# A two-layer transformer block with adaptive layer norm: layer 0 scored once instead of twice, wider contractions, an fp32 second expert product

## The chip, the cores and the metric

The kernel runs on one core of a Trainium2 chip. A core has a matrix engine (PE, with its weight loads PEld), a vector engine (DVE), an activation engine (ACT), a general engine (POOL) and an engine that here only issues DMAs (SP). The metric is the device time of one execution in microseconds (us); less is better.

## The reference

Eight batches of 512 rows of width 128 pass two layers. Each layer normalises, modulates with a row from a small conditioning matrix, runs attention, and then a feed-forward part; both are added back with a gate. What is computed, cut to what the change touches:

```python
# layer 0 attention: 16 heads of 8, relative positions, no causal mask
content = jnp.einsum('bihd,bjhd->bhij', q + u_bias, k)
pos = _relative_shift(jnp.einsum('bihd,jhd->bhij', q + v_bias, p))
attn = jax.nn.softmax((content + pos) * scale, axis=-1)
head = jnp.einsum('bhij,bjhd->bihd', attn, v)
# layer 0 feed-forward: 2 shared experts and 8 routed ones, top 2 weighted
h = _gelu(jnp.einsum('td,edh->eth', xf, W1) + b1[:, None, :])     # 128 -> 512
y = jnp.einsum('eth,ehd->etd', h, W2) + b2[:, None, :]            # 512 -> 128
# layer 1 attention: 2 x 8 heads of 8, causal, difference of two softmaxes
attn = jax.nn.softmax(scores + causal, axis=-1)
w = attn[:, :, 0] - lam * attn[:, :, 1]
# layer 1 feed-forward: one expert with relu, then a layer norm
```

The relative shift makes the position term of a row three-piece: columns up to the row's own index come from one end of the position table, one column is zero, and the columns beyond it come from the table's other end, with the query of the *next* row. So a 128-wide diagonal block holds entries of both kinds.

## The kernel before, in words

The program has six phases with a barrier between them: setup (0 to 47 us of the profiled execution), proj (47 to 320), heads (layer 0 attention, 320 to 1899), ffn (layer 0 experts and layer 1's projections, to 2747), h1 (layer 1 attention, to 3465) and tail (layer 1's feed-forward, to 3692). Every engine runs its own list of instructions in the order in which the code writes it, and waits on counters. There is no scheduler: what stands in the lists is the order.

*proj* runs over the eight batches as a pipeline of three stages (adaptive norm, norm, projections). Queries, keys and the position queries are split into three bf16 parts (L439, L442), so that products of parts stand in for an fp32 product. `store_stack` (L352 to L354) writes for each of the three tensors six copies of parts ("slots" of 8 rows each, 48 rows) to DRAM by SP: 18 stores a batch. The same SP queue issues the small load of the modulation row, `modv<-mod_d` (L504), for which DVE's next batch waits (L429).

*heads* runs 32 groups of 4 heads. A group's scores are computed twice. Sixteen "max" units (one head, 128 queries; `pe_max`, L883 to L896) give query-major scores in a 512-wide bank and the diagonal block in another bank; DVE takes their row maxima (L1005, L1008), and these are transposed, negated (L1017) and sent by DMA into row 64 of the query operand (`send_max`, L816). Sixteen "exp" units (one head, 128 keys; `pe_exp`, L921 to L937) compute key-major scores with 65-row contractions, in which the sent row subtracts the maximum; ACT exponentiates (L1078, L1081) and PE multiplies with the values (`pe_pv`, L948, and L952 for the diagonal block). Beside it, the position queries of the next group are rotated: PE L866, two DVE products (L997), three POOL sums (L1052, L1056, L1059).

*ffn* takes ten experts a batch. Up: 12 bf16 matmuls of 512 columns (L1538 to L1540). Gelu on ACT (L1489). Then the hidden tensor is split in two bf16 parts on DVE (L1328, L1331) and POOL (L1447), and down is again 12 bf16 matmuls (L1564 to L1566).

*h1* is laid out like heads, without positions: 16 max units (48-row contraction, L1732, and a mask, L1734) and 16 exp units (68 rows, L1753, L1755) per group, a DVE maximum per unit (L1807), an ACT exponential per unit (L1868), and four products with the values (L1765). The maxima of group g+1 are taken beside the exponentials of group g.

*tail* is a pipeline of six stages over the batches, with layer norms whose reciprocal root is a logarithm and an exponential on ACT (L408, L413), each with its own function table.

Of the kernel before, what the change touches and what calls it, by code (L numbers as in the profile page):

```python
# [26 lines left out]
F32 = mybir.dt.float32  # L27
# [5 lines left out]
P = 128  # L33
# [10 lines left out]
KM = 64  # L44
Q_PARTS = (0, 0, 1, 1, 0, 2)
K_PARTS = (0, 1, 0, 1, 2, 0)
# [18 lines left out]
def build(nc, a, out):  # L65
    with ExitStack() as ctx:
# [6 lines left out]
        def dram(name, shape, dt=F32):  # L73
# [3 lines left out]
        qs_d = dram("qs_d", [NG, KC, GH * S], BF16)  # L77
        qv_d = dram("qv_d", [NG, KC, GH * S], BF16)
        ks_d = dram("ks_d", [NG, KC, GH * S], BF16)
# [6 lines left out]
        nm_d = dram("nm_d", [NG, GH, S], BF16)  # L86
        qs1_d = dram("qs1_d", [NG, KC, GH * S], BF16)
        ks1_d = dram("ks1_d", [NG, KC, GH * S], BF16)
# [8 lines left out]
        masks = sb("masks", [P, 4 * P + 2], BF16)  # L97
        mask_t_low, mask_t_up = masks[:, 0:P], masks[:, P:2 * P]
        mask_low, mask_up = masks[:, 2 * P:3 * P], masks[:, 3 * P:4 * P]
        corner_t, corner = masks[:, 4 * P:4 * P + 1], masks[:, 4 * P + 1:4 * P + 2]  # L100
# [5 lines left out]
        rot_cos = sb("rot_cos", [P, S])  # L106
        rot_sin = sb("rot_sin", [P, S])
# [8 lines left out]
        down_hi, down_lo = sb("down_hi", [P, NE + NSH, HC, D], BF16), sb("down_lo", [P, NE + NSH, HC, D], BF16)  # L116
# [23 lines left out]
        bank = [ctx.enter_context(nc.psum_tensor(n, [P, S], F32))  # L140
                for n in ("exp0", "exp1", "expdiag0", "expdiag1", "max0", "max1", "maxdiag", "outsum")]
        exp_bank, expdiag_bank, max_bank = bank[0:2], bank[2:4], bank[4:6]
        maxdiag_bank, out_bank = bank[6], bank[7]
# [3 lines left out]
        def barrier(eng, k):  # L147
# [15 lines left out]
        S_DVE = ["eps", "ones", "bias_u", "bias_v", "bias_sh", "identb", "masks", "pe_hi", "pe_lo", "silu_1p", "silu_r", "silu",  # L163
# [11 lines left out]
        masks_f = sb("masks_f", [P, 4 * P + 2], F32, setup_scope)  # L175
        setup_scope.close()
        const_loads = [(ident[:, :], a["c_ident"]), (masks_f[:, :], a["c_masks"]),
                       (mean_w[:, :], a["c_mean"]), (head_ones[:, :], a["c_headones"]),
                       (head16_mean[:, :], a["c_head16"]), (tie_low[:, :], a["c_tie"]),
                       (ones_row[:, :], a["c_ones"]), (rot_cos[:, :], a["c_cos"]), (rot_sin[:, :], a["c_sin"]),  # L180
# [9 lines left out]
        def setup_sp(sp):  # L190
# [8 lines left out]
            for slot in range(PARTS):  # L199
                for hg in range(HG):  # L200
                    sp.dma_start(ws_d[hg, slot * DH:(slot + 1) * DH].rearrange("d (h k) -> (d h) k", h=GH),
                                 wp_part[K_PARTS[slot]][32 * hg:32 * hg + 32, :]).then_inc(setup_store, 16)
            sp.wait_ge(setup_store, 16 * (2 + PARTS * HG))

        def setup_v(v):
            vec_e = nc.vector
            vec_e.memset(eps_col[:, :], EPS).then_inc(setup_dve, 1)
            vec_e.memset(ones_col[:, :], 1.0).then_inc(setup_dve, 1)
            v.wait_ge(load_const, 16 * len(const_loads))
# [4 lines left out]
            vec_e.tensor_copy(masks[:, :], masks_f[:, :]).then_inc(setup_dve, 1)  # L214
            vec_e.tensor_copy(pe_hi[:, :], pe_f[:, :]).then_inc(setup_dve, 1)
# [97 lines left out]
        qs = [sb(f"qs{i}", [KM + 1, GH, S], BF16, heads_scope) for i in range(2)]  # L313
        ks = [sb(f"ks{i}", [KM + 1, GH, S], BF16, heads_scope) for i in range(2)]
        qvs = [sb(f"qvs{i}", [KC, GH, S], BF16, heads_scope) for i in range(2)]
        wps = [sb(f"wps{i}", [KC, GH, 2 * P], BF16, heads_scope) for i in range(2)]
# [3 lines left out]
        rot_c = [sb(f"rot_c{i}", [P, S], F32, heads_scope) for i in range(2)]  # L320
        rot_s = [sb(f"rot_s{i}", [P, S], F32, heads_scope) for i in range(2)]
        a_full = [sb(f"a_full{i}", [P, S], F32, heads_scope) for i in range(2)]
        prob = [sb(f"prob{i}", [P, GH, S], F32, heads_scope) for i in range(2)]
# [319 lines left out]
        def proj_a(act):  # L643
# [34 lines left out]
            for t in range(PROJ_STAGES - 1):  # L678
                body(*elements(t, PROJ_STAGES))
# [409 lines left out]

# [1238 lines left out]
```

## Time and profile before

| what | value |
| --- | --- |
| runs, us | 3706.76, 3691.94, 3698.53 (median 3698.53) |
| profiled execution: span | 3691.4 us |
| mean granted clock of PE, of full speed | 0.804 |
| PE busy | 3055.5 us, 83% |
| DVE busy | 1931.2 us, 52% |
| ACT busy | 1091.6 us, 30% |
| POOL busy | 917.4 us, 25% |

The profiled execution and the timed runs are separate executions of one program; the median lies 7 us above the span. Busy shares are means over six phases that have different limits, so the stages are read apart further down. "PEclk" is the clock that the matrix engine was granted, as a share of 2.4 GHz; 0.50 is its lower level, 1.2 GHz.

### The profile page before, as it was taken

How to read it: one execution, taken by the hardware profiler on the slowest of the kernel's cores; microseconds unless marked ns; L12 is line 12 of the kernel's file. 1: busy time of each engine (PE TensorE's matmuls, PEld its weight loads, DVE VectorE, ACT ScalarE, POOL GpSimd, SP SyncE). 2: the span in 40 equal slices, each digit the busy share in tenths (PEclk: the TensorE clock that was granted, in tenths of full speed). 3: DMA queues.
4: the chain of work that ended last, by engine and by line, in shares of the span. 5: the costliest groups of instructions: out<-in, count | busy, mean ns of one | idle time of the engine just before them, and what ended most of it. 6: DMA issues, size and time to landing. Idle time of an engine off the chain costs nothing. (4 is left out here: it accounts for less than half of the span.)

```text
span 3691.4 us, 55069 instructions
## 1 busy us (share of the span) xinstructions
PE 3055.5 (83%) x18970; PEld 1401.0 (38%) x18970; DVE 1931.2 (52%) x2921; ACT 1091.6 (30%) x1923; POOL 917.4 (25%) x749
## 2 busy tenths in 40 slices
PE   3543999999999999999967777877839999999666
PEld 1221455555555555555533233333313333333122
DVE  3543344444444444444427888888854444444464
ACT  2220222222222222222224444444412333333344
POOL 2332333333222233333303444444530000000000
PEclk9665899999999999999978889888965555555588
DMA  4432111111111111111101111222112111111121
GB/s 142 148 142 71 25 28 28 28 28 28 25 24 21 28 28 28 28 28 28 25 22 39 61 64 57 70 70 70 67 60 47 41 43 46 40 40 43 49 63 34
DMA packets 113722, 180.45 MB, mean 49 GB/s; under 512 B 21436, under 2 KB 63942, under 8 KB 112262
## 3 DMA queue, kind: packets, MB, share of 16 engines
q1 hardware_dynamic: 113542, 177.70, 17.3%
q8 instruction: 156, 2.56, 0.3%
q14 instruction: 24, 0.20, 0.0%
HBM read 101.32 MB, written 76.20 MB: 48 GB/s over the span
## 5 line engine op out<-in xcount | busy, mean ns | idle before, releaser
L1078 ACT ACTIVATE prob<-exp 128x512 f32<-128x512 f32 x512 | 305.8, 597 | 1256.0 <-PE exp L930 1256.0
L1005 DVE TENSOR_REDUCE row_max<-max 128x1 f32<-128x512 f32 x512 | 354.2, 692 | 509.0 <-PE max L891 508.4
L1052 POOL TENSOR_TENSOR a_full<-rot_c,rot_s 128x512 f32<-128x512 f32 x128 | 162.1, 1266 | 1080.6 <-DVE rot_s L997 1080.6
L1868 ACT ACTIVATE prob_h<-exp 128x256 f32<-128x256 f32 (+3 forms) x512 | 218.0, 438 | 517.9 <-PE exp L1755 517.8
L1564 PE MATMUL max<-hid_hi,down_hi 128*128 128x512 bf16 x320 | 149.2, 466 | 139.9 <-POOL hid_lo L1447 139.6
L1807 DVE TENSOR_REDUCE row_max<-max 128x1 f32<-128x384 f32 (+1 forms) x256 | 160.0, 625 | 199.7 <-PE max L1734 199.7
L997 DVE TENSOR_TENSOR rot_c<-max,rot_cos 128x512 f32<-128x512 f32 x128 | 88.6, 692 | 334.9 <-PE max L866 314.0
L921 PE MATMUL exp<-a_lo,pe_hi 128*128 128x256 bf16 (+3 forms) x896 | 263.7, 294 | 0.0
L921 PE MATMUL exp<-a_hi,pe_hi 128*128 128x256 bf16 (+3 forms) x896 | 261.8, 295 | 0.0
L921 PE MATMUL exp<-a_hi,pe_lo 128*128 128x256 bf16 (+3 forms) x896 | 261.6, 296 | 0.0
L1447 POOL TENSOR_TENSOR hid_lo<-hid,hid_hi 128x512 bf16<-128x512 f32 x160 | 207.1, 1296 | 211.3 <-DVE hid_hi L1328 211.3
L1331 DVE TENSOR_TENSOR hid_lo<-hid,hid_hi 128x512 bf16<-128x512 f32 x160 | 243.2, 1520 | 5.5
L1753 PE MATMUL exp<-q_h,k_h 68*128 68x256 bf16 (+3 forms) x512 | 231.7, 472 | 1.2 <-ACT prob_h L1868 0.7
L925 PE MATMUL exp<-qs,ks 65*128 65x512 bf16 x512 | 202.7, 396 | 10.9 <-DMA nm_d<-neg_max 10.8
L883 PE MATMUL max<-ks,qs 48*128 48x512 bf16 x512 | 202.2, 395 | 6.8 <-DVE rot_c L997 3.0
L1328 DVE CAST hid_hi<-hid 128x512 bf16<-128x512 f32 x320 | 187.8, 625 | 19.5 <-ACT hid L1489 19.4
L1807 DVE TENSOR_REDUCE row_max<-expdiag 128x1 f32<-128x128 f32 (+1 forms) x256 | 91.2, 357 | 142.7 <-PE expdiag L1734 141.4
L1765 PE MATMUL outsum<-prob_h,val_h 128*32 128x512 f32 (+3 forms) x1024 | 165.5, 739 | 0.4 <-ACT prob_h L1868 0.4
L866 PE MATMUL max<-qvs,wps 48*128 48x512 bf16 x256 | 91.0, 439 | 88.5 <-DMA wps<-ws_d 51.0
L1056 POOL TENSOR_TENSOR a_hi<-rot_c,rot_s 128x512 bf16<-128x512 f32 x128 | 162.2, 1267 | 3.9 <-PE exp L930 3.9
L889 PE MATMUL max<-pe_hi,a_hi 128*128 128x128 bf16 (+3 forms) x512 | 155.9, 305 | 0.0
L1755 PE MATMUL exp<-masks,identb 128*128 128x128 bf16 x512 | 154.4, 314 | 0.0
(305 smaller groups left out, 6691.3 us busy)
## 6 DMA issues: line engine op xcount, KB each, us to landing
vx_d<-vx SPq DMA_DIRECT2D x16, 1024.0 KB, 4.9
o_d<-out_sb SPq DMA_DIRECT2D x64, 256.0 KB, 2.1
w_all<-w_d SPq DMA_DIRECT2D x8, 2048.0 KB, 7.2
qs_d<-part_q SPq DMA_DIRECT2D x96, 128.0 KB
ks_d<-part_k SPq DMA_DIRECT2D x96, 128.0 KB
val<-vx_d SPq DMA_DIRECT2D x32, 256.0 KB, 3.3
val_h<-vx_d SPq DMA_DIRECT2D x32, 256.0 KB, 3.8
qv_d<-part_qv SPq DMA_DIRECT2D x48, 128.0 KB
```

What stands on the lines that cost most here:

```text
L883: nc.tensor.matmul(dst[:, :], q_blk, ks[par][0:KC, h, :], start=True, stop=False, skip_group_check=True)
L921: mm = nc.tensor.matmul(out_ap, pe_part[:, table + j0:table + j0 + P], a_part[par][:, h, cols], start=False, stop=False, skip_group_check= ...
L925: nc.tensor.matmul(dst[:, :], k_blk, qs[par][:, h, :], start=True, stop=False, skip_group_check=True)
L1005: nc.vector.tensor_reduce(row_max[:, h, ib:ib + 1], max_bank[item % 2][:, :], AX_X, ALU.max).then_inc(max_used.sem, 1)
L1078: nc.scalar.activation(prob[jb % 2][:, h, :], exp_bank[u % 2][:, :], ACT.Exp, scale=SCALE).then_inc(exp_used.sem, 1)
L1328: ve.tensor_copy(hid_hi[i % 2][:, c, :], hid[i % 2][:, c, :]).then_inc(hid_split_v.sem, 1)
L1331: ve.tensor_tensor(hid_lo[i % 2][:, c, :], hid[i % 2][:, c, :], hid_hi[i % 2][:, c, :], ALU.subtract).then_inc(hid_split_v.sem, 1)
L1447: nc.gpsimd.tensor_tensor(hid_lo[i % 2][:, c, :], hid[i % 2][:, c, :], hid_hi[i % 2][:, c, :], ALU.subtract).then_inc(hid_split_g.sem, 1)
L1753: nc.tensor.matmul(dst[:, j0:S], k_h1[k][:, h, j0:j0 + P], q_h1[k][:, h, j0:S], start=True, stop=False, skip_group_check=True)
L1765: mm = nc.tensor.matmul(out_bank[32 * h:32 * h + 32, j0:S], val_h1[k][:, jb, h, :], prob_h1[jb % 2][:, h, j0:S], start=(jb == 0), stop=(jb ...
L1807: ve.tensor_reduce(row_max1[:, h, ib:ib + 1], bank[EXP_BANKS + m % MAX_BANKS][:, 0:(ib + 1) * P], AX_X, ALU.max).then_inc(h1_max_used.sem, 1)
L1868: nc.scalar.activation(prob_h1[jb % 2][:, h, jb * P:S], bank[u % EXP_BANKS][:, jb * P:S], ACT.Exp, scale=SCALE).then_inc(h1_exp_used.sem, 1)
```

## The change

1. Layer 0 scores are computed once, query-major, with all three position products. `pe_score` (L898 to L909) writes 512 columns into one of two score banks and the diagonal block into a single `diag` bank. DVE merges: `copy_predicated` (L986) overwrites the part of the 128x128 diagonal block in the score bank where the mask `upper` is set (its set value is 1.0019, so that no reading of its bits gives a zero). One `tensor_tensor_reduce` (L990) adds a mask for the zero column, scales by -SCALE, moves the row to SBUF and keeps its minimum, which is the negated maximum. ACT exponentiates in SBUF with that minimum as bias; PE transposes the 128x512 result in fp32 in four blocks (L919); ACT copies the transposes into `prob_t`; PE multiplies with the values (L937). No diagonal product is left, nor a sent maximum.
2. The rotation is one DVE product of 1024 columns (L974) instead of two of 512.
3. The operands have 96 rows (zero beyond 48), in layer 1 the exp operands 128 rows. Each of the three parts is stored once (`store_parts`, L357 to L359: nine stores a batch), and the loads repeat them (`slots_in`).
4. The hidden tensor is not split; the second expert product is four fp32 matmuls per expert (L1518).
5. ACT's table set that holds both logarithm and exponential is loaded ahead in proj, ffn and tail.
6. Layer 1 takes 11 max items and 11 exp items a group in place of 16 and 16 (narrow ones share a bank and an instruction), the maxima two groups ahead, and the copy of its sum on ACT.

The core of the diff:

```diff
+KP = 96
+Q_SLOTS = (((0,), 3), ((1,), 2), ((2,), 1))
-        def store_stack(sp, dst, b, parts, order, done):
-            for slot in range(PARTS):
-                sp.dma_start(groups(dst, b)[:, slot * DH:(slot + 1) * DH].rearrange("g d (h n) -> g (d h) n", h=GH),
-                             parts[order[slot]][:, :]).then_inc(done, 16)
+        def store_parts(sp, dst, b, parts, done):
+            for i in range(NPART):
+                sp.dma_start(groups(dst, b)[:, i * DH:(i + 1) * DH].rearrange("g d (h n) -> g (d h) n", h=GH),
+                             parts[i][:, :]).then_inc(done, 16)
...
+                nc.tensor.matmul(dst[:, :], q_blk, ks[par][:, h, :], start=True, stop=False, skip_group_check=True)
+                for n, (a_part, pe_part) in enumerate(parts):
+                    nc.tensor.matmul(dst[:, 0:i1], a_part[:, h, near], pe_part[:, S:S + i1], start=False,
+                                     stop=(n == 2), skip_group_check=True)
                 if ib < NB - 1:
...
+                pe.wait_ge(diag_merged.sem, diag_merged.at(UNITS0 * g + u))
+                nc.tensor.matmul(dia, q_blk, ks[par][:, h, i0:i1], start=True, stop=False, skip_group_check=True)
+                for n, (a_part, pe_part) in enumerate(parts):
+                    mm = nc.tensor.matmul(dia, a_part[:, h, far], pe_part[:, i0:i1], start=False, stop=(n == 2),
+                                          skip_group_check=True)
+                mm.then_inc(score_ready.sem, 1)
...
+            def pe_group(pe, b, j):
...
+                for s in range(UNITS0):
+                    pe_score(pe, b, j, s)
+                    if s >= 2:
+                        pe_turn(pe, b, j, s - 2)
...
+                    if s in (4, 5, 7, 8) and before:
+                        pe_pv(pe, *last, (4, 5, 7, 8).index(s))
+                    if s in (3, 6, 9, 12) and after:
+                        pe_rotate(pe, *ahead, s // 3 - 1)
...
+                nc.vector.copy_predicated(src[:, i0:i0 + P], upper[:, :].bitcast(mybir.dt.int32), diag_bank[:, 0:P]).then_inc(diag_merged.sem, 1)
...
+                nc.vector.tensor_tensor_reduce(out=prob[u % 4][:, :], in0=src[:, :], in1=edge_mask[:, S - i0:2 * S - i0],
+                                               scale=-SCALE, scalar=3.0e38, op0=ALU.add, op1=ALU.min,
+                                               accum_out=row_max[j % 2][:, u:u + 1]).then_inc(score_moved.sem, 1)
...
                 for c in range(HC):
-                    nc.tensor.matmul(out_ap, w_hi, hi, start=(c == 0 and i != 1), stop=False)
-                    nc.tensor.matmul(out_ap, w_lo, hi, start=False, stop=False)
-                    mm = nc.tensor.matmul(out_ap, w_hi, lo, start=False, stop=(c == HC - 1 and i != 0))
+                    pe.wait_ge(gelu_done.sem, gelu_done.at(NX * HC * b + HC * i + c + 1))
+                    mm = nc.tensor.matmul(out_ap, down_w[:, EXPERTS[i], c, :], hid[i % 2][:, c, :],
+                                          start=(c == 0 and i != 1), stop=(c == HC - 1 and i != 0))
...
+        KN = 96
+        MAX_ITEMS = [(0, (0, 1, 2, 3)), (1, (0, 1)), (1, (2, 3))] + [(ib, (h,)) for ib in (2, 3) for h in range(GH)]
+        EXP_ITEMS = [(jb, (h,)) for jb in (0, 1) for h in range(GH)] + [(2, (0, 1)), (2, (2, 3)), (3, (0, 1, 2, 3))]
...
+            act.preload_act_table_set("natural_log_exp_and_others")
```

What stands in PE's list in the middle of the heads phase before: a max unit (banks `max`, `maxdiag`) and the start of an exp unit (banks `exp`, `expdiag`); the operands are named moving and stationary, `qs` and `ks` the slots, `a_hi` and `a_lo` the rotated position queries, `pe_hi` and `pe_lo` the position table.

```order
L883 MATMUL max<-ks,qs 128x512
L885 MATMUL max<-pe_hi,a_hi 128x256
L887 MATMUL max<-masks,identb 128x1
L889 MATMUL max<-pe_hi,a_hi 128x256
L891 MATMUL max<-masks,identb 128x128
L894 MATMUL maxdiag<-ks,qs 128x128
L895 MATMUL maxdiag<-pe_hi,a_hi 128x128
L896 MATMUL maxdiag<-masks,identb 128x128
L925 MATMUL exp<-qs,ks 128x512
```

The same place in the changed list: one score unit, the four transposes of the unit two before it, and a quarter of the previous group's product with the values.

```order
L898 MATMUL score<-ks,qs 128x512
L900 MATMUL score<-pe_hi,a_hi 128x128
L900 MATMUL score<-pe_lo,a_hi 128x128
L900 MATMUL score<-pe_hi,a_lo 128x128
L904 MATMUL score<-pe_hi,a_hi 128x384
L904 MATMUL score<-pe_lo,a_hi 128x384
L904 MATMUL score<-pe_hi,a_lo 128x384
L907 MATMUL diag<-ks,qs 128x128
L909 MATMUL diag<-pe_hi,a_hi 128x128
L909 MATMUL diag<-pe_lo,a_hi 128x128
L909 MATMUL diag<-pe_hi,a_lo 128x128
L919 MATMUL turn<-ident,prob 128x128 x4
```

The unit has taken over all three position products, its mask matmuls are gone, and behind it stand transposes in place of a second score unit.

DVE's list at the same place before: the end of the rotations of a group, then its maxima.

```order
L997 TENSOR_TENSOR rot_c<-max,rot_cos 128x512
L997 TENSOR_TENSOR rot_s<-max,rot_sin 128x512
L1005 TENSOR_REDUCE row_max<-max 128x1 x4
L1008 TENSOR_REDUCE row_max_diag<-maxdiag 128x4
L1005 TENSOR_REDUCE row_max<-max 128x1 x4
L1008 TENSOR_REDUCE row_max_diag<-maxdiag 128x4
```

And in the changed list: two units and a rotation. The reduction is two rows of the instruction list, the second of which reads its accumulator.

```order
L986 COPY_PREDICATED score<-upper,diag 128x128
L990 ISA prob,row_top<-score,edge_mask 128x512
L990 ISA row_top 128x1
L974 TENSOR_TENSOR rot<-rot_pair,rot_tab 128x1024
L986 COPY_PREDICATED score<-upper,diag 128x128
L990 ISA prob,row_top<-score,edge_mask 128x512
L990 ISA row_top 128x1
```

DVE now stands between each score unit and its exponential, with three rows a unit in place of one and a quarter.

PE's list in the ffn phase before, from the last up chunk of one expert through half of its predecessor's second product:

```order
L1538 MATMUL expdiag<-h_hi,up_hi 128x512
L1539 MATMUL expdiag<-h_hi,up_lo 128x512
L1540 MATMUL expdiag<-h_lo,up_hi 128x512
L1564 MATMUL max<-hid_hi,down_hi 128x512
L1565 MATMUL max<-hid_hi,down_lo 128x512
L1566 MATMUL max<-hid_lo,down_hi 128x512
```

And in the changed list, where the second product is four fp32 matmuls that wait for ACT's gelu alone:

```order
L1497 MATMUL turn<-h_hi,up_hi 128x512
L1498 MATMUL turn<-h_hi,up_lo 128x512
L1499 MATMUL turn<-h_lo,up_hi 128x512
L1518 MATMUL rot_pair<-hid,down_w 128x512 x4
L1497 MATMUL score<-h_hi,up_hi 128x512
```

The order of up and down is kept; only the second product's instructions and what they wait for differ.

## Rows read from the trace of the kernel before

**Rows 1.** The page's 40 slices of the span: busy tenths, granted clock.

```profile
PE   3543999999999999999967777877839999999666
PEclk9665899999999999999978889888965555555588
```

**Rows 2.** Windows by stage: us; busy PE, PEld, DVE, ACT, POOL; PEclk, DMA, GB/s.

```profile
47.00:320.00 273.00, 119.63 (x288) 55.81 (x286) 125.95 (x169) 68.82 (x114) 83.96 (x75) 0.67 0.37 130
320.00:375.00 55.00, 34.61 (x135) 10.77 (x136) 28.00 (x43) 0.00 (x0) 15.57 (x13) 0.50 0.11 23
375.00:1899.00 1524.00, 1483.61 (x12794) 801.49 (x12792) 622.75 (x960) 368.43 (x640) 444.05 (x371) 0.96 0.13 26
1899.00:2747.00 848.00, 601.61 (x2272) 253.29 (x2272) 682.80 (x900) 336.76 (x519) 367.68 (x280) 0.83 0.18 61
2747.00:3465.00 718.00, 679.41 (x3200) 223.10 (x3200) 331.28 (x665) 218.00 (x512) 0.00 (x0) 0.50 0.17 41
3465.00:3692.00 227.00, 130.51 (x256) 50.56 (x256) 130.63 (x144) 97.78 (x134) 0.00 (x0) 0.81 0.18 56
```

**Rows 3.** Timeline of proj, SP's stores and DVE: start, us, work, [idle before].

```profile
202.52 8.13 SPq L354 DMA_DIRECT2D qs_d<-part_q  x6
203.97 0.94 DVE L429 TENSOR_SCALAR ht<-ln_normed,modv 128x512 f32<-128x512 f32 x1 [11.34 <-DMA modv<-mod_d]
...
221.90 0.54 DVE L429 TENSOR_SCALAR xn<-ln_normed,vec 128x512 f32<-128x512 f32 x1
...
227.03 0.98 SPq L504 DMA_DIRECT2D modv<-mod_d  x1
```

**Rows 4.** Timeline of heads, PE alone.

```profile
1201.06 1.07 PE L948 MATMUL outsum<-prob,val 128*32 128x512 f32 x8
...
1202.81 0.39 PE L925 MATMUL exp<-qs,ks 65*128 65x512 bf16 x1
1203.03 0.38 PE L921 MATMUL exp<-a_hi,pe_hi 128*128 128x512 bf16 x1
...
1203.68 0.22 PE L930 MATMUL exp<-masks,identb 128*128 128x128 bf16 x1
1203.74 0.22 PE L935 MATMUL expdiag<-qs,ks 65*128 65x128 bf16 x1
...
1204.12 0.60 PE L866 MATMUL max<-qvs,wps 48*128 48x512 bf16 x2
1204.66 0.39 PE L925 MATMUL exp<-qs,ks 65*128 65x512 bf16 x1
...
1205.97 0.39 PE L883 MATMUL max<-ks,qs 48*128 48x512 bf16 x1
...
1207.08 0.39 PE L883 MATMUL max<-ks,qs 48*128 48x512 bf16 x1
```

**Rows 5.** Timeline of the tail: fp32 transposes, an fp32 product, a table load.

```profile
3585.19 0.60 PE L2143 MATMUL max<-ident,x 128*128 128x128 f32 x4
...
3585.24 1.28 ACT L408 ACT_TABLE_LOAD   x1
...
3586.54 0.69 ACT L408 ACTIVATE ln_log_var<-outsum,eps_col 128x512 f32<-128x512 f32 x1
...
3587.35 3.70 PE L2135 MATMUL outsum<-act_hid,down_w 128*128 128x512 f32 x8 [1.56 <-ACT ln_log_var L408]
```

**Rows 6.** The page's costliest groups, two of DVE: busy, mean ns, idle before.

```profile
L1005 DVE TENSOR_REDUCE row_max<-max 128x1 f32<-128x512 f32 x512 | 354.2, 692 | 509.0 <-PE max L891 508.4
...
L1331 DVE TENSOR_TENSOR hid_lo<-hid,hid_hi 128x512 bf16<-128x512 f32 x160 | 243.2, 1520 | 5.5
```

**Rows 7.** Timeline of setup, a DVE instruction that waits for DVE.

```profile
43.15 0.48 DVE L608 MEMSET vx<- 128x512 f32 x1 [0.17 <-DVE vx L606]
```

**Rows 8.** Windows inside ffn (seven batches) and inside h1, columns as in rows 2.

```profile
2054.00:2695.00 641.00, 491.99 (x1879) 206.86 (x1878) 557.20 (x729) 275.73 (x428) 305.52 (x234) 0.87 0.19 64
3000.00:3100.00 100.00, 98.15 (x456) 31.77 (x455) 45.99 (x94) 31.69 (x74) 0.00 (x0) 0.50 0.19 46
```

More of the change, by code:

```diff
@@ L96, in build @@
         identb = sb("identb", [P, P], BF16)
[L97 to L100, printed above, removed]
+        masks = sb("masks", [P, 2 * P], BF16)
+        mask_t_low, mask_low = masks[:, 0:P], masks[:, P:2 * P]
+        edge_mask = sb("edge_mask", [P, 2 * S])
+        upper = sb("upper", [P, P])
         mean_w = sb("mean_w", [P, P])
@@ L656, in edges @@
                 act.wait_ge(p2_pe.sem, p2_pe.at("edge", b))
[L657 removed]
+                nc.scalar.mul(edge[:, 0:S - 1], bank[5][:, 0:S - 1], SCALE).then_inc(p2_act.sem, 1)
             def body(adaln_of, norm_of, project_of):
@@ L840, in sp_all, with by_batch, beside @@
+            def by_batch(eng, group):
+                for j in range(HG):
+                    group(0, j)
+                with eng.Fori(1, B - 1) as b:
+                    for j in range(HG):
+                        group(b, j)
+                for j in range(HG):
+                    group(B - 1, j)
+            def beside(b, j, k):
+                return b + (j + k) // HG, (j + k) % HG
             def sp_all(sp):
+                sp.wait_ge(heads_init, n_init)
+                sp.dma_start(wps[0:KC].rearrange("k g h n -> k g (h n)"), ws_d.rearrange("g k n -> k g n")).then_inc(weights_in, 16)
@@ new lines, in pe_pv @@
+                mm.then_inc(pv_done.sem, 1)
+            def pe_group(pe, b, j):
+                g = HG * b + j
+                before, after = not is_int(g, 0), not is_int(g, NG - 1)
+                last, ahead = beside(b, j, -1), beside(b, j, 1)
+                for s in range(UNITS0):
+                    pe_score(pe, b, j, s)
+                    if s >= 2:
+                        pe_turn(pe, b, j, s - 2)
+                    elif before:
+                        pe_turn(pe, *last, UNITS0 + s - 2)
+                    if s == 2 and before:
+                        pe_max(pe, *last)
+                    if s in (4, 5, 7, 8) and before:
+                        pe_pv(pe, *last, (4, 5, 7, 8).index(s))
+                    if s in (3, 6, 9, 12) and after:
+                        pe_rotate(pe, *ahead, s // 3 - 1)
@@ new lines, in dve_max, with dve_group @@
+            def dve_max(v, g):
+                v.wait_ge(max_turned.sem, max_turned.at(g + 1))
+                v.wait_ge(max_stored.sem, max_stored.at(16 * g))
+                nc.vector.tensor_copy(max_rows[0:UNITS0, :], rot_pair[0:UNITS0, 0, 0:P]).then_inc(max_copied.sem, 1)
+            def dve_group(v, b, j):
+                g = HG * b + j
+                for s in range(UNITS0):
+                    dve_score(v, b, j, s)
+                    if s == 3 and not is_int(g, 0):
+                        dve_max(v, g - 1)
+                    if s in (4, 7, 10, 13) and not is_int(g, NG - 1):
+                        dve_rotate(v, g + 1, s // 3 - 1)
@@ L1828, in group @@
-            def group(g, k, r, first=False):
-                ahead = following(g, k, r)
-                if ahead is not None:
-                    row_maxima(ahead[0], 0)
-                if not first:
-                    sums(g - 1)
-                if ahead is not None:
-                    for h in range(1, GH):
-                        row_maxima(ahead[0], h)
-                    negatives(ahead[0], ahead[1])
+            def group(g, k, r):
+                ahead = following(g, k, r)
+                for s in range(NI):
+                    if ahead is not None:
+                        row_maxima(ahead[0], s)
+                    if s == 4 and not (isinstance(g, int) and (g < 1 or g + 1 >= NG)):
+                        negatives(g + 1, (k + 1) % H1_BUFS)
+                if ahead is not None:
+                    pad(ahead[0])
```

698 lines of the change are left out of this document (310 added, 388 removed).

## The prediction

> **What bounds the kernel now.** I read the 40 slices first [rows 1], then cut the span at the phases [rows 2], then looked inside each phase for the engine that never waits. In heads the matrix engine is busy 1484 of 1524 us at a granted clock of 0.96: its list of instructions is the time. In ffn it is busy 602 of 848 us; in the seven steady batches, 91.6 us each, DVE is busy 79.6 and PE 70.3 [rows 8], so there the limit is DVE with PE close behind. In h1 PE is busy 98% of a steady stretch, but at 0.50, the lower clock of 1.2 GHz [rows 8]. In proj and tail no engine is busy much over half the time; chains of waits set them. In proj the chain is a queue: SP issues eighteen stores a batch, 8.13 us for each six, and only behind them the small load on which DVE waited 11.34 us; from the first store (202.52) to that load (227.03) are 24.5 us, and with the four small DMAs ahead of the stores a batch takes about 29.8 [rows 3].
>
> **Proj.** Nine stores a batch go, at 8.13/6 = 1.35 us each: 12.2 us. SP would then need 29.8 - 12.2 = 17.6. Next late is DVE's own chain: from its modulated row (203.97) to the normalised one (221.90 + 0.54) 18.5 us with its waits [rows 3]. I take 18 a batch: 8 x (29.8 - 18) = -94; bounds -65 (DVE's chain stretches to 21.7) and -110.
>
> **Heads.** A group of four heads now has 16 max units of 1.11 us (1205.97 to 1207.08), 16 exp units of about 1.3 with their mask matmuls (1202.81 to 1204.12), rotations of 0.54 each (1204.12 to 1204.66) and four value products of 1.07 and more [rows 4]. 1579/32 = 49 us with the start [rows 2].
>
> After, a unit is four times 512 columns and four times 128. Spacing is 0.22 for 512 (1202.81 to 1203.03) and 0.06 for 128 (1203.68 to 1203.74): 4 x 0.22 + 4 x 0.06 = 1.12. Four fp32 transposes: the row is 0.60, which holds the end of the last one (a single 512 lasts 0.38 and is followed after 0.22), so 0.5 in a queue [rows 5]. Bounds: 0.43, and, if each cost its share of an fp32 product (3.70/4 for 512 columns, so 0.23 for 128), 0.93. Per group 16 x (1.12 + 0.5) + 4 x 1.07 + 4 x 0.54 + 0.2 = 32.6 us; the diagonal product, the mask matmuls and the second score pass are gone.
>
> Will another engine be late? DVE's new operations have no row, so I bound them. The reduction over 128x512 takes 0.69 [rows 6]; the new one reads two operands and writes, and has a second small row: 0.69 at least, 1.38 if it makes two passes; I take 0.8, near the row, plus 0.15 for the accumulator. The predicated copy of 128x128 I put at 0.30 (its share of 0.69 and a fixed part; bounds 0.2 and 0.5), and DVE waits 0.17 for its own result [rows 7]. Per unit 1.42, plus four rotations of 1.3: 28 us a group, 38 at the upper bound with longer rotations. Queued behind DVE's waiting reduction is the next merge, and PE waits for that merge before the next diagonal block, since there is one diagonal bank; PE has 0.9 us of the next unit's wide part and 0.5 of transposes to run meanwhile, so 1.42 is just covered. ACT has two instructions of about 0.58 (368.43/640) a unit: 19 us. POOL has its twelve sums of 1.2 (444.05/371): 14 us [rows 2]. Both are under PE's 32.6. The loads are issued a group ahead and move at 26 GB/s now against 130 in proj [rows 2]; I cost them at nothing, and twice the traffic would still fit.
>
> So heads takes 32 x 32.6 + 30 for start and end = 1073 against 1579: -505. Bounds: -580 (transposes at 0.43, start hidden) and -325 (DVE's 38.2).
>
> **Ffn.** DVE loses L1331 (243 us) and the cast beside it, POOL its share; these were in front of the second product. PE gets dearer: four fp32 matmuls take 3.70 us, 3.45 in a queue [rows 5], where twelve bf16 ones take 12 x 0.22 = 2.6 [rows 4]: +0.85, ten times a batch. PE's 70.3 us become 78.8 [rows 8], and PE is the limit. With little waiting I take 80 a batch against 91.6: 8 x 11.6 = -93, with fewer table loads on ACT -95. Bounds: -170 (all PE work at the full clock, 72 a batch, and the edges shorter) and +30 (the new waits for gelu alone cost 15 us a batch).
>
> **H1.** PE's columns per group do not change: scores and masks 2 x 7168, maxima 512. At the spacing of 0.22 for 512, that of the full clock, this is 6.4 us, and four value products of 512 to 128 columns at 1.07 for 512 add 2.7 [rows 4], with turns between tile shapes 9.7. Before, 718/32 = 22.4 [rows 2]. DVE's and ACT's rows become eleven each plus four and one small ones: DVE 331/32 = 10.4 now, about 9 after; ACT 218/32 = 6.8 now, about 7 after [rows 2]. All three engines are near 10, so I take 11.5 a group and 40 for the start: 410, -310, if PE gets the full clock. At the lower clock the same list takes about 18 and the phase 620: -100. Which? Heads has 0.96 and h1 0.50 while PE is as busy in both [rows 2], so busy time alone does not decide; in heads most columns are contracted over 128 rows, in h1 over 48 and 68, which become 96 and 128. That speaks for the full clock and is no proof.
>
> **Tail.** In the logarithm step ACT loads a table for 1.28 us and starts 0.02 us after it [rows 5], and another for the exponential. Two such loads leave each of about ten steps: -25; bounds 0 and -33. By the Trainium skill (ScalarE: Activation LUTs, What ACT_TABLE_LOAD costs) each switch also drains the engine, 2.66 us in all, which would make about -53; the row shows no such gap behind the load.
>
> **Sum.** -94 - 505 - 95 - 310 - 25 = -1029. The profiled execution's span is 3691.4, the median of the runs 7 above: 3691 - 1029 + 7 = 2669, say 2665 us.
>
> **Rivals.**
>
> *H1 stays at the lower clock.* For it: a whole phase at 0.50 with PE 98% busy [rows 8], and rows of zeros may not count. Against: heads. 2669 + 210 = 2880.
>
> *DVE bounds heads.* The merge and the fused reduction with its accumulator are new; at two passes a unit is 2.05 us and the group 38.2 with rotations, 180 us more than I take: 2850. For it: PE's cover is 1.4 us and DVE's need 1.42. Against: DVE is busy 41% of heads now [rows 2].
>
> *Everything tighter.* The lower ends together: -110 - 580 - 170 - 370 - 33 = -1263, 2435.
>
> *The other side: the transposes cost the clock.* Heads gets 64 fp32 transposes a group between its matmuls, and ffn gets fp32 products. If PE were granted 1.2 GHz there, a group of heads would take 61 us (1990, +412), a batch of ffn 145 (+400), h1 would stay low (-100); with proj and tail 3691 + 412 + 400 - 100 - 94 - 25 + 7 = 4290. It decides at a mean clock of about 0.57 in heads, where that phase costs 1890 and eats the rest of the gain. For it: h1's 0.50, which shows that a busy PE can be held low for a whole phase; that alone gives it 3 in 100. Against: the tail has 0.81 with fp32 transposes and products in it [rows 2, 5], and two thirds of a unit stay bf16 over 128 rows. By the Trainium skill (TensorE: Matmul & The Clock Gate, Part 4: PE-mode transpose) transposes do not engage the full clock since they count differently as activity; no stretch of steady transposes is in this trace that could show it.
>
> **How the numbers follow.** My forecast 0.58, with 2580 to 2760 as its own range; h1 at the lower clock 0.20; DVE 0.12; tighter 0.07; the slower side 0.03. The range over the cases reaches from 2500 to 2900: it takes in the first two rivals and half of the tighter one, and leaves the far ends. About 0.5% is what a measurement of this kernel can tell from no change, and no case lies near it except mixtures of the last: faster 0.96, same 0.01, slower 0.03.
>
> **What would show it.** In the windows by phase: heads near 1073 with PE busy over 90% and a clock over 0.9; the value 32.6 as the distance of like units 16 apart. If PE's idle time there ends on DVE's merge, the DVE rival is right. In ffn PE busier than DVE, 80 us a batch. In h1 PEclk near 1.0 and 11 to 12 us a group; at 0.5 the first rival. In proj SP's two sets of stores at about 4 us each and 18 us a batch. In tail no table load between L408's and L413's like. The prediction is wrong if heads' clock falls, or if the waits between PE, DVE and ACT in a unit add more than 0.4 us each.

## The result, and the profile after

The changed kernel takes 2812.59 us (median of four runs, 2808.3 to 2817.36) against 3697.19: a ratio of 0.7612, 95% interval 0.7594 to 0.7629. The forecast was 2665 in a range of 2500 to 2900. (Two later runs of the kernel before, made beside the experiments, took 3591 and 3602 us at a mean clock of 0.835 in place of 0.80; they are not in that ratio, and what makes the difference was not looked into.)

The profiled execution has a span of 2806.5 us. Its slices of busy time and granted clock, which answer to [rows 1]:

```profile
PE   2763999899999999999399999999837677767476
PEclk9675999999999999999699999999868888888689
```

The windows by phase, which answer to [rows 2] (us; busy PE, PEld, DVE, ACT, POOL; PEclk, DMA, GB/s), are proj, heads, ffn, h1 and tail:

```profile
42.00:242.00 200.00, 122.30 (x288) 56.59 (x288) 150.39 (x173) 46.48 (x97) 79.66 (x61) 0.72 0.40 131
242.00:1351.00 1109.00, 1015.33 (x8480) 661.40 (x8608) 657.79 (x1709) 662.68 (x1056) 464.94 (x384) 0.97 0.12 34
1351.00:2049.00 698.00, 601.10 (x1920) 273.79 (x1952) 271.39 (x420) 317.99 (x506) 150.78 (x120) 0.92 0.20 67
2049.00:2600.00 551.00, 378.81 (x3168) 198.34 (x3200) 280.45 (x473) 209.38 (x385) 0.00 (x0) 0.82 0.18 55
2600.00:2806.00 206.00, 130.25 (x256) 51.15 (x256) 130.82 (x144) 68.12 (x112) 0.00 (x0) 0.82 0.19 59
```

Cut in both traces at the first instruction of each phase on DVE, the 885 us of the two spans divide so:

| phase | before | after | gain | forecast |
| --- | --- | --- | --- | --- |
| proj | 279 | 200 | 79 | 94 |
| heads | 1586 | 1110 | 476 | 505 |
| ffn | 842 | 697 | 145 | 95 |
| h1 | 723 | 552 | 171 | 310 |
| tail | 221 | 206 | 15 | 25 |

Heads, proj and tail came near; h1 is 139 us short, and ffn gave 50 more than forecast.

**Heads** is what the sum said. Two like instructions of DVE one group apart (start, duration, instruction):

```profile
602.58 0.27 DVE L997 COPY max_rows<-rot_pair 16x128 f32<-16x128 f32 x1
...
635.07 0.27 DVE L997 COPY max_rows<-rot_pair 16x128 f32<-16x128 f32 x1
```

That is 32.5 us a group; 32.6 was the sum. PE is busy 92% at 0.97. The page's groups show DVE's new instructions, which had no row before (busy, mean ns, idle before):

```profile
L990 DVE CUSTOM_DVE_ANT_0 prob<-score,edge_mask 128x512 f32<-128x512 f32 x512 | 354.3, 692 | 91.5 <-PE turn L919 36.5
...
L986 DVE COPY_PREDICATED score<-upper,diag 128x128 f32<-128x128 int32 x512 | 150.7, 294 | 334.0 <-PE diag L909 330.6
```

The fused reduction takes 0.69, the lower bound, just as the plain reduction of the same size [rows 6], and the merge 0.29. DVE waits 331 us for PE's diagonal blocks: it is early, not late.

**H1** is where the gain is missing. One group of SP's and PE's timeline, two answers put side by side; SP's issues first:

```profile
2304.03 0.39 SPq L1669 DMA_DIRECT2D o_d<-out_sb  x1
2304.72 1.66 SPq L368 DMA_DIRECT2D q_h<-qs_d  x2
2306.57 0.31 SPq L371 DMA_DIRECT2D q_h<-qs_d  x1
2306.99 1.10 SPq L371 DMA_DIRECT2D k_h<-ks_d  x3
2308.27 0.36 SPq L1665 DMA_DIRECT2D val_h<-vx_d  x1
```

and PE's rows around the turn of the group:

```profile
2308.72 0.22 PE L1720 MATMUL score<-masks,identb 128*128 128x128 bf16 x1
2312.92 0.29 PE L1694 MATMUL turn<-k_h,q_h 96*128 96x128 bf16 x1 [3.99 <-DMA val_h<-vx_d]
2313.00 0.31 PE L1696 MATMUL turn<-masks,identb 128*128 128x128 bf16 x1
2313.11 0.31 PE L1694 MATMUL turn<-k_h,q_h 96*128 96x128 bf16 x1
```

PE stands at the start of each group, 3.99 us here and 3.2 to 4.0 over the phase (3.7 on average), until the seven loads for it have landed. SP issues them only behind the store of an earlier group: PE comes to them 4.2 us after the first issue (2304.72 to 2308.9), and they need 8.2 (to 2312.92). After the stall a 128-column matmul is spaced 0.11 (2313.00 to 2313.11), twice the 0.06 of [rows 4]. The windows behind the stall show the granted clock (us; busy PE, PEld, DVE, ACT, POOL; PEclk, DMA, GB/s):

```profile
2313.00:2318.50 5.50, 5.28 (x38) 2.75 (x40) 2.08 (x3) 1.69 (x3) 0.00 (x0) 0.50 0.00 0
2319.00:2326.00 7.00, 6.29 (x61) 3.24 (x58) 5.79 (x10) 4.14 (x8) 0.00 (x0) 1.00 0.26 78
```

PE has fallen to 1.2 GHz and stays there for some 6 us. The groups follow each other after 15.6 to 17.2 us, 16.5 on average.

In the kernel before, the first of three loads was issued 36.8 us ahead of the matmul that needed it, 1.7 groups of 21.6 us:

```profile
3001.06 0.33 SPq L1703 DMA_DIRECT2D q_h<-qs_d  x1
...
3037.90 0.28 PE L1732 MATMUL expdiag<-k_h,q_h 48*128 48x128 bf16 x1
```

Those three loads had landed 4.9 us after the first issue, by 3005.99. So the stall has two parents: the shorter lead, and the seven loads in place of three. By these numbers three loads at the new lead would leave a stall of about 0.7 us; this is an estimate, and no run took the two apart.

### The profile page after: what moved, and what is told of

Read it like the earlier page. It is cut to its first block and busy times, and to the rows that moved or that the text cites. A ratio compares the mean times of both kernels' runs of the same rounds, so it can differ in the third digit from the quotient of the medians.

```text
span 2806.5 us, 44436 instructions
## 1 busy us (share of the span) xinstructions
PE 2253.6 (80%) x14138; PEld 1247.0 (44%) x14330; DVE 1499.4 (53%) x2958; ACT 1306.4 (47%) x2160; POOL 695.7 (25%) x569
## 5 line engine op out<-in xcount | busy, mean ns | idle before, releaser
L1059 ACT ACTIVATE prob<-prob,row_top 128x512 f32<-128x512 f32 x512 | 369.9, 722 | 206.3 <-DVE row_top L990 206.0
L1045 ACT COPY prob_t<-turn 128x512 f32<-128x512 f32 x512 | 299.0, 584 | 251.2 <-PE turn L919 249.2
L990 DVE CUSTOM_DVE_ANT_0 prob<-score,edge_mask 128x512 f32<-128x512 f32 x512 | 354.3, 692 | 91.5 <-PE turn L919 36.5
L1842 ACT ACTIVATE prob_h<-score 128x512 f32<-128x512 f32 (+1 forms) x352 | 196.3, 560 | 349.0 <-PE score L1720 180.1
L986 DVE COPY_PREDICATED score<-upper,diag 128x128 f32<-128x128 int32 x512 | 150.7, 294 | 334.0 <-PE diag L909 330.6
L1518 PE MATMUL rot_pair<-hid,down_w 128*128 128x512 f32 x640 | 303.8, 621 | 24.4 <-DVE moe L1302 22.4
L919 PE MATMUL turn<-ident,prob 128*128 128x128 f32 x2048 | 314.5, 277 | 6.3 <-issue 5.1
L1021 POOL TENSOR_TENSOR a_full<-rot 128x512 f32<-128x512 f32 x128 | 163.2, 1275 | 608.2 <-DVE rot L974 608.2
L919 PEld LDWEIGHTS turn<-ident,prob 128*128 128x128 f32 x2048 | 217.7, 142 | 8.0 <-issue 8.0
L898 PE MATMUL score<-ks,qs 96*128 96x512 bf16 x512 | 199.1, 389 | 18.2 <-POOL a_lo L1028 16.5
L1518 PEld LDWEIGHTS rot_pair<-hid,down_w 128*128 128x128 f32 x640 | 124.3, 198 | 178.7 <-issue 132.4
L1025 POOL TENSOR_TENSOR a_hi<-rot 128x512 bf16<-128x512 f32 x128 | 163.3, 1275 | 0.0
L974 DVE TENSOR_TENSOR rot<-rot_pair,rot_tab 128x1024 f32<-128x1024 f32 x128 | 156.1, 1220 | 12.6 <-PE rot_pair L882 11.1
```

The costliest lines, as they stand in the source:

```text
L898: nc.tensor.matmul(dst[:, :], q_blk, ks[par][:, h, :], start=True, stop=False, skip_group_check=True)
L919: mm = nc.tensor.transpose(turn_bank[u % 2][:, jb * P:(jb + 1) * P], prob[u % 4][:, jb * P:(jb + 1) * P], ident[:, :])
L974: nc.vector.tensor_tensor(rot[h % 2][:, :, :], rot_pair[:, :, :], rot_tab[:, :, :], ALU.mult).then_inc(rot_used.sem, 1)
L990: nc.vector.tensor_tensor_reduce(out=prob[u % 4][:, :], in0=src[:, :], in1=edge_mask[:, S - i0:2 * S - i0], scale=-SCALE, scalar=3.0e38, o ...
L1021: nc.gpsimd.tensor_tensor(a_full[h % 2][:, :], rot[h % 2][:, 0, :], rot[h % 2][:, 1, :], ALU.add).then_inc(a_steps.sem, 1)
L1025: nc.gpsimd.tensor_tensor(a_hi[par][:, h, 0:S], rot[h % 2][:, 0, :], rot[h % 2][:, 1, :], ALU.add).then_inc(a_steps.sem, 1)
```

## The experiments

**1. Layer 1's loads, issued earlier.** The queries and keys of a buffer are free when its group's exp items are done; the values when its products are. The values also get a counter of their own, so that the maxima do not wait for them.

```diff
             def group(g, k, r):
+                if not isinstance(g, int):
+                    sp.wait_ge(h1_exp_ready.sem, h1_exp_ready.at(NI * (g + 1)))
+                    load(g + H1_BUFS, k)
+                    sp.wait_ge(h1_pv_done.sem, h1_pv_done.at(NB * (g + 1)))
+                    load_values(g + H1_BUFS, k)
                 sp.wait_ge(h1_copied.sem, h1_copied.at(g + 1))
                 sp.dma_start(one(o1_d, g), out_sb1[:, :]).then_inc(h1_stored.sem, 16)
-                if not isinstance(g, int):
-                    sp.wait_ge(h1_pv_done.sem, h1_pv_done.at(NB * (g + 1)))
-                    load(g + H1_BUFS, k)
...
```

> The changed kernel, but in layer 1 SP reloads the query and key slots of a buffer as soon as the exp items of its group are done, and the values after the group's last product; before, both wait for the last product and for the copy of the sum, and are issued behind its store. Theory (the loads are late because the maxima are now taken two groups ahead with the same four buffers, and the 4 us stall per group also leaves the matrix engine at the lower clock afterwards): the wait of the maxima on the loads, 4.0 us a group, goes to under 0.5 us; the rows of 0.31 us for a 128-column matmul right after it become 0.22; a group falls from 16.8 us to 10 to 12, h1 from 546 to 350 to 400, granted clock over 0.95, the whole kernel to about 2640. Rival A (the clock is low for the list of instructions itself, the wait is only where it falls): clock stays near 0.82, a group loses the 4 us alone, 13 us, h1 about 430, kernel about 2695. Rival B (the queue of SP or the DMA rate is the limit, 8 DMAs and 0.9 MB a group): the wait moves to the values or the store, h1 stays over 500.

Measured: 2654.65 us (2651.21 to 2663.06), 158 less than the changed kernel. H1 as a whole and a steady stretch of it (columns as above):

```profile
2055.00:2447.00 392.00, 319.16 (x3168) 171.62 (x3200) 278.31 (x473) 209.16 (x385) 0.00 (x0) 0.94 0.25 77
2200.00:2300.00 100.00, 89.95 (x920) 48.87 (x928) 76.57 (x130) 60.10 (x111) 0.00 (x0) 1.00 0.27 83
```

The phase falls from 552 to 392, the clock is 1.00 in the steady stretch, a group takes 10.8 us (DVE's L1794 at 2202.10 and 2212.94). The gain is 5.7 us a group. Of the stall of 3.7 only 0.34 is left. The rest is the lower clock behind it: from the first matmul of a group to the one of 384 columns into `rot_pair`, the same instructions take 5.6 us in the changed kernel (2312.92 to 2318.49) and 3.1 here (2180.55 to 2183.64). Both rivals fall: the clock is not that of the list, and the queue now carries the same DMAs at 77 GB/s over the phase in place of 55.

**2. The same with the old contractions**, 48 and 68 rows.

```diff
-        KN = 96
+        KN = 64
...
-                    nc.tensor.matmul(dst[:, x * w:(x + 1) * w], q_h1[k][0:KN, h, i0:w], k_h1[k][0:KN, h, 0:w], start=True,
+                    nc.tensor.matmul(dst[:, x * w:(x + 1) * w], q_h1[k][0:KC, h, i0:w], k_h1[k][0:KC, h, 0:w], start=True,
```

> The kernel with early layer-1 loads, and the layer-1 contractions back at 48 rows (maxima) and 68 rows (exp) in place of 96 and 128; nothing else differs, and no arithmetic is left out. Theory (the number of contracted rows is what took h1 from the clock of 0.50 to the higher one): granted clock in h1 falls to 0.50 to 0.6 and a group takes 17 to 20 us, h1 600 to 680, kernel 2850 to 2930. Rival (the merging into 11 items, or the higher share of products with the values, did it; rows are free): clock stays where the early-load kernel has it, and only the turn between 48 and 128 rows costs, 0.1 us at 32 places a group, 3 us: h1 about 100 us more than with early loads.

Measured: 2969.01 us (2963.08 to 2972.65). The steady stretch of h1:

```profile
2300.00:2400.00 100.00, 99.72 (x476) 34.06 (x472) 41.67 (x67) 32.49 (x59) 0.00 (x0) 0.50 0.14 45
```

PE is never idle and is granted 1.2 GHz throughout; a group takes 21.0 us and h1 712, 320 more. This is more than the 17 to 20 and 600 to 680 expected. With 96 and 128 rows, the added ones zeros, the same list is nearly twice as fast.

**3. The kernel before with only those rows widened**, in its old list of 16 and 16 units.

```diff
-        q_h1 = [sb(f"q_h1{i}", [KM + GH, GH, S], BF16, h1_scope) for i in range(H1_BUFS)]
+        q_h1 = [sb(f"q_h1{i}", [P, GH, S], BF16, h1_scope) for i in range(H1_BUFS)]
...
-                nc.tensor.matmul(dst[:, 0:w], q_h1[k][0:KC, h, i0:w], k_h1[k][0:KC, h, 0:w], start=True, stop=False,
+                nc.tensor.matmul(dst[:, 0:w], q_h1[k][0:KN, h, i0:w], k_h1[k][0:KN, h, 0:w], start=True, stop=False,
```

> The kernel before with only the layer-1 contractions widened: 96 zero-filled rows for the maxima, 128 for the exp units, in the old list of 16 and 16 units and the old narrow loads. Theory (rows decide the clock): granted clock in h1 rises from 0.50 to over 0.9 and h1 falls from 718 to 400 to 480; kernel about 3400 to 3450. Rival (it takes the new list of items as well): clock stays at 0.50 and h1 at 700 to 720, kernel within 20 us of 3698.

Measured: 3358.88 us, one run.

```profile
2741.00:3132.00 391.00, 324.04 (x3168) 167.20 (x3200) 301.81 (x665) 205.37 (x512) 0.00 (x0) 0.95 0.33 77
3000.00:3100.00 100.00, 90.13 (x900) 46.76 (x904) 81.35 (x181) 57.72 (x144) 0.00 (x0) 1.00 0.32 78
```

H1 falls from 723 to 391 by the rows alone, to 11.1 us a group from 21.6, below the 400 to 480 expected. Experiment 1 has 10.8 us a group and 392 in all. So everything else that the change does in layer 1 (11 items, the maxima two groups ahead, seven loads, ACT's copy) is worth 0.3 us a group once the loads come early, and nothing over the phase; with the loads as the change issues them it costs 160 us.

**4. The transposes twice.**

```diff
-                for jb in range(NB):
+                for jb in 2 * list(range(NB)):
                     mm = nc.tensor.transpose(turn_bank[u % 2][:, jb * P:(jb + 1) * P],
```

> The changed kernel with every fp32 transpose of the heads phase issued twice into the same place (64 more a group). Theory (heads is bound by the matrix engine, four transposes cost 0.43 to 0.5 us, and they do not lower the granted clock): 16 x 0.45 = 7.2 us a group more, less the 2.6 us that the engine idles now: heads 1108 + 150 to 240, granted clock there stays at 0.97. Rival A (transposes count as idle for the clock): with half of the instructions transposes the clock in heads falls below 0.9 and the phase grows by over 300 us. Rival B (DVE and ACT bind heads): under 100 us more.

Measured: 2995.74 us, one run. The heads phase:

```profile
242.00:1538.00 1296.00, 1219.76 (x10528) 884.86 (x10656) 665.84 (x1712) 641.54 (x1057) 465.05 (x384) 0.98 0.11 30
```

Cut at the markers of the table it grows by 180 us (like instructions are 38.8 us apart in place of 32.5, for 16 sets of four), and the granted clock is 0.98. PE binds heads, and at twice the share of transposes nothing happens to the clock. By the Trainium skill (TensorE: Matmul & The Clock Gate, Part 4: PE-mode transpose) transposes do not engage the full clock; here, between bf16 matmuls, they do not lower it either.

**5. Heads at 48 rows.**

```diff
-                q_blk, near, far = qs[par][:, h, i0:i1], slice(i0, i1), slice(i0 + 1, i1 + 1)
+                q_blk, near, far = qs[par][0:KC, h, i0:i1], slice(i0, i1), slice(i0 + 1, i1 + 1)
```

(and the keys, position queries and rotation weights likewise)

> The changed kernel with the score, diagonal and rotation products of the heads phase contracting 48 rows in place of 96 (the other 48 are zeros, so nothing is left out). Theory (in heads most columns are contracted over 128 rows in any case, so the granted clock does not depend on these rows; what they save is the turn between 48-row and 128-row matmuls, about 0.1 us each at four places a unit): clock stays over 0.95, a group of 32.5 us becomes 35 to 39, heads 1108 becomes 1190 to 1310. Rival A (the rows hold up the clock here as in layer 1): clock under 0.8 and heads over 1400. Rival B (the turn is hidden): heads within 15 us of 1108.

Measured: 2991.84 us, one run; heads 1293, 183 more, 38.3 us a group, at a clock of 0.97. Two pieces of PE's timeline, of the 48-row kernel and then of the changed one:

```profile
700.40 0.27 PE L904 MATMUL score<-pe_hi,a_lo 128*128 128x256 bf16 x1
700.60 0.23 PE L907 MATMUL diag<-ks,qs 48*128 48x128 bf16 x1
700.76 0.23 PE L909 MATMUL diag<-pe_hi,a_hi 128*128 128x128 bf16 x1
700.83 0.22 PE L909 MATMUL diag<-pe_lo,a_hi 128*128 128x128 bf16 x1
```

```profile
700.55 0.33 PE L904 MATMUL score<-pe_hi,a_lo 128*128 128x384 bf16 x1
700.72 0.22 PE L907 MATMUL diag<-ks,qs 96*128 96x128 bf16 x1
700.78 0.22 PE L909 MATMUL diag<-pe_hi,a_hi 128*128 128x128 bf16 x1
```

With 48 rows the diagonal's first matmul starts 0.20 after the 256-column one before it, which otherwise takes 0.11, and is followed after 0.16 in place of 0.06: 0.1 us at each change between 48 and 128 rows. With 96 rows both are gone. The wide rows thus pay twice for different reasons: by the clock in h1, by the turn in heads.

**6. POOL out of DVE's way in proj.**

```diff
-            eng.tensor_tensor(parts[i][:, :], src[:, :], ones_col[:, :].broadcast_to([P, S]), ALU.mult).then_inc(steps.sem, 1)
+            n = 32 if eng is nc.gpsimd and tag == "qv" else S
+            eng.tensor_tensor(parts[i][:, 0:n], src[:, 0:n], ones_col[:, :].broadcast_to([P, n]), ALU.mult).then_inc(steps.sem, 1)
...
```

> The changed kernel with POOL's five split instructions per batch in proj cut from 512 to 32 columns: it leaves out the split of the position queries beyond column 32 of each batch. Theory (in proj DVE's split of the queries runs at 1.4 to 1.6 us an instruction where the same instruction takes 0.69 elsewhere, because POOL works at the same time; DVE's chain is what sets the 21.5 us a batch): with POOL out of the way DVE's rows fall to 0.69 and a batch to 17.5 to 18.5, proj 197 to about 170. Rival (the doubling has another cause, a DMA or the write of bf16, or SP's stores set the time): rows stay over 1.2 us and the batch at 21.

Measured: 2790.95 us, one run; proj 200 became 180. The changed kernel, with POOL beside DVE, and then the one with short POOL instructions:

```profile
141.25 1.64 DVE L464 TENSOR_TENSOR part_q<-qu,ones_col 128x512 bf16<-128x512 f32 x1
...
142.42 1.37 POOL L464 TENSOR_TENSOR part_qv<-rest_qv,ones_col 128x512 bf16<-128x512 f32 x1
142.93 1.41 DVE L467 TENSOR_TENSOR rest_q<-qu,part_q 128x512 f32<-128x512 f32 x1
```

```profile
146.48 0.68 DVE L465 TENSOR_TENSOR part_q<-qu,ones_col 128x512 bf16<-128x512 f32 x1
147.19 0.69 DVE L468 TENSOR_TENSOR rest_q<-qu,part_q 128x512 f32<-128x512 f32 x1
```

DVE's instruction takes twice as long while POOL runs one. Without that a batch takes 17.0 to 18.8 us in the middle of the phase (DVE's like instructions), 18.0 on average, in place of 21.7. The phase gains 20 where about 27 was expected: the last two batches were already down to 18.0 and 16.4, and lose less. The next to be late is SP: in four of the eight batches DVE now waits 0.7 to 2.3 us for the load of the modulation row.

**7. The second expert product alone, in the kernel before.**

```diff
-                    nc.tensor.matmul(out_ap, w_hi, hi, start=(c == 0 and i != 1), stop=False)
-                    nc.tensor.matmul(out_ap, w_lo, hi, start=False, stop=False)
-                    mm = nc.tensor.matmul(out_ap, w_hi, lo, start=False, stop=(c == HC - 1 and i != 0))
+                    pe.wait_ge(gelu_done.sem, gelu_done.at(NX * HC * b + HC * i + c + 1))
+                    mm = nc.tensor.matmul(out_ap, down_w[:, EXPERTS[i], c, :], hid[i % 2][:, c, :],
+                                          start=(c == 0 and i != 1), stop=(c == HC - 1 and i != 0))
...
```

> The kernel before with only the second expert product changed: no split of the hidden tensor, four fp32 matmuls an expert, no split of that weight in proj, and no table preload. Theory (the split on DVE and POOL was what PE waited for, and once PE is busy without gaps it also gets the full clock for more of the phase): ffn 848 to 700 to 740, 76 to 80 us a batch, PEclk from 0.87 to over 0.93 in the steady batches; heads and h1 unchanged, kernel 3550 to 3600. Rival (a good part of the 147 us came from the table preloads): ffn stays over 770.

Measured: ffn 727 us, 115 less than the 842 in the traces of the kernel before and of experiment 3. It is one run; the total, 3594.87, is of little use against runs of the kernel before that lie 100 us apart, and the one made beside it took 3602, without a trace that would show in which phase it was shorter. Proj was 14 us longer, which was not looked into. A steady stretch:

```profile
2070.00:2570.00 500.00, 464.61 (x1494) 209.86 (x1493) 198.93 (x314) 254.76 (x393) 109.14 (x89) 0.95 0.22 75
```

PE is busy 93% at 0.95, where it had 77% at 0.87 [rows 8]. A steady batch takes 82 to 84 us, more than the 76 to 80 expected, from 97 to 99 before.

**8. Without the table preloads.**

```diff
-            act.preload_act_table_set("natural_log_exp_and_others")
...
-                    if i == 2:
-                        act.preload_act_table_set("natural_log_exp_and_others")
...
```

> The changed kernel without the preloads of the table set. Theory (a load costs its 1.28 us on ACT and nothing behind it, and ACT is on the chain only in the tail): tail 210 to about 226, ffn at most 10 us more, proj unchanged, kernel about 2835. Rival A (each switch also drains the engine, 2.66 us): tail over 235. Rival B (ffn gained its extra 50 us by the preloads): ffn over 740.

Measured: 2864.21 us, one run; tail 224 (18 more), ffn 722 (25 more). Proj and h1, 5 and 6 more, stay within what other runs of the same code show (198 to 205 and 552 to 559). The loads of the tail stand in two groups of 11; one of them in the timeline:

```profile
2756.36 1.28 ACT L433 ACT_TABLE_LOAD   x1
2757.66 0.69 ACT L433 ACTIVATE ln_log_var<-outsum,eps_col 128x512 f32<-128x512 f32 x1
```

22 x 1.28 = 28 us of loads cost the tail 18. A drain behind each, as the Trainium skill states it (ScalarE: Activation LUTs, What ACT_TABLE_LOAD costs), does not show: the next activation starts 0.02 us after the load. In ffn the theory was too low: the preloads save 13 loads there, 17 us, and are worth 25. Why more than their own length was not taken apart. Experiments 7 and 8 together, 115 and 25, account for ffn's 145.

**9. The copy of the maxima one unit earlier**, in heads.

```diff
-                    if s == 3 and not is_int(g, 0):
+                    if s == 2 and not is_int(g, 0):
                         dve_max(v, g - 1)
```

> The changed kernel with DVE's copy of the transposed maxima (heads phase) one unit earlier, behind its unit 2 in place of unit 3. Theory (heads is bound by the matrix engine, and its largest single wait, 67 us over the phase, is the first rotation of a group waiting for that copy, which is queued behind DVE's unit 3): the wait goes, heads 1110 becomes 1045 to 1080. Rival (the wait only moves to the next link between PE and DVE, the single diagonal bank): heads stays within 15 us of 1110.

Measured: 2777.96 us, one run; heads 1071, 38 less. What the rotation's matmuls waited for (us, times), in the changed kernel and then in this one:

```profile
  DVE max_rows L997: 66.8, 54
  issue: 47.4, 7
  DMA qvs<-qv_d: 37.7, 1
  DVE rot L974: 11.0, 6
```

```profile
  issue: 39.0, 1
  DMA qvs<-qv_d: 37.5, 1
  DVE rot L974: 11.0, 6
```

The wait is gone and nothing took its place. (The 66.8 counts PE and its weight load together, so about half of it was time.)

**10. Experiments 1 and 9 together.**

> Both improvements: early layer-1 loads and the early copy of the maxima. If both waits were on the chain and do not touch each other, 2655 less 30 to 65: 2590 to 2625 us; if the early copy only moves the wait, 2640 to 2660.

Measured: 2611.76 us (2610.2 to 2619.79, five runs), a ratio of 0.7069 to the kernel before, interval 0.7047 to 0.709: faster than both kernels. The two gains add: by the totals 158 and 35 of 201.

## Why the prediction was right in range, and where its middle was off

The total lies in the range of 2500 to 2900, and not in the 2580 to 2760 that the forecast's own mechanism allowed. The wider range was drawn for rivals that did not occur, and ffn gave 50 us more than was taken. So that the number was met is in part luck.

*Heads* held in each step. The unit of 1.62 us was measured as 1.55 to 1.56 (699.83 to 701.39, then 702.94, in the changed kernel's timeline), the price of the four transposes 0.45 for 0.5, DVE's reduction at its lower bound. The 0.2 us for the group's own small steps was too little: the rotation waited for DVE's copy, 1.2 us a group, which I had not put into the chain. The errors cancel to 32.5; 32 groups are then 1040 us. Of the other 70, start and end took about 33, where 30 was put. The other 37 lie at a place that the sum put at nothing: five times, where the loop over the batches begins a new round, the next group comes 39.5 to 41.1 us after the last in place of 32.5, as from the 635.07 above to

```profile
674.60 0.27 DVE L997 COPY max_rows<-rot_pair 16x128 f32<-16x128 f32 x1
```

PE stands 3.2 to 3.6 us there and then runs at the lower clock for a while (0.50 from 526.9 to 532.0). Why it stands was not looked into.

*H1* is the failed step. The sum took 11.5 us a group from the rows of three engines and made the clock its only question. That question was answered as forecast (experiments 2 and 3). What the sum left out is the wait for the loads, which has no term in it: with the maxima two groups ahead and four buffers as before, PE came to the loads 4.2 us after their first issue, where it had been 36.8, and there were seven of them in place of three. The engines' rows are right, as experiment 1 shows with 10.8 us; the 16.5 came from SP's list, whose place relative to PE's list I did not work out. The rival of the lower clock put the total at 2880, which lies nearer to 2813 than 2665 does, but by chance: the phase's 0.82 is what follows the stall, not the clock of the list. Its price was too small as well: at the lower clock the list takes 21.0 us a group and 712 in all (experiment 2), where 18 and 620 were put, so that almost nothing would have been gained.

*Ffn* had the mechanism, and the batch after the change as well: 80 us were taken, and like instructions are 78 to 81 apart. What was mis-sized is the batch before. The 641 us of [rows 8] were divided by seven batches, but like instructions were 97 to 99 us apart, so that the stretch holds six and a half. One batch before, and then one after:

```profile
2142.29 0.75 DVE L1352 SCALAR_TENSOR_TENSOR x<-moe,mod_kept,x_kept 128x512 f32<-128x512 f32 x1 [1.38 <-POOL moe L1455]
2239.89 0.75 DVE L1352 SCALAR_TENSOR_TENSOR x<-moe,mod_kept,x_kept 128x512 f32<-128x512 f32 x1 [1.39 <-POOL moe L1455]
...
1474.69 0.75 DVE L1316 SCALAR_TENSOR_TENSOR x<-moe,mod_kept,x_kept 128x512 f32<-128x512 f32 x1 [1.38 <-POOL moe L1410]
1554.69 0.75 DVE L1316 SCALAR_TENSOR_TENSOR x<-moe,mod_kept,x_kept 128x512 f32<-128x512 f32 x1 [1.38 <-POOL moe L1410]
```

With 98.1 and 79.4 as means the sum would have been 8 x 18.7 = 149, and 145 was measured. That the 80 was met is again errors that cancel. PE's work in a batch before was 75.2 us at 0.87 (492 of 641 us), and with the dearer product it would have been 84; it is 74.3, at a granted clock of 0.97:

```profile
1450.00:1950.00 500.00, 467.64 (x1521) 214.67 (x1546) 209.28 (x334) 248.80 (x397) 115.51 (x94) 0.97 0.21 70
```

PE still waits 5 us a batch, and the preloads, put at 2 us for the phase, were worth 25 (experiment 8, in which a batch takes 82 to 84).

*Proj* lacked that DVE slows when POOL works beside it (experiment 6): 21.7 us a batch for the 18 taken, at the bound. By the batches alone that would be 65; 79 came, since the time behind the last batch's projections also fell by 26 us, where SP has half of its stores left. *Tail* was 15 for 25: by experiment 8 two thirds of the loads' length lay on the chain.

The slower side's rival fell by experiment 4, DVE's by its row of 692 ns.

## What to carry to other kernels

When work is moved ahead by a group, move its loads ahead too, or count the buffers again: the lead of a DMA is the distance between two lists, and no engine's busy time shows it. Divide a stretch into batches by the distance of like instructions. A stall of the matrix engine is dearer than its length when the clock falls behind it, and a phase that no longer stalls is shorter than its old rows say, so rows of a phase should be read with the clock at which they ran. A contraction that is short of rows may be filled with zeros without adding columns; try that alone first, since here a few lines alone took 332 us off layer 1's attention in the kernel before.

## What the runs showed of the hardware that was not expected

- A matrix engine that is busy 99.7% was granted 1.2 GHz for a whole phase with contractions of 48 and 68 rows, and 2.4 GHz with the same list at 96 and 128 rows, of which the added ones hold zeros (experiments 2 and 1: 712 against 392 us).
- In heads the same 48 rows left the clock at 0.97, and cost 0.1 us at each change to 128 rows (experiment 5).
- Doubled fp32 transposes left it at 0.98 (experiment 4).
- DVE's 128x512 fp32 instruction in SBUF went from 0.69 to 1.4 to 1.6 us while POOL ran one (experiment 6).
- The fused add, scale and minimum over 128x512 costs 692 ns, as a plain reduction does, and its accumulator row 0.08.
